# Attention with rounded weights: turning the probabilities one step later, and the query deviations ahead of the normalisation on GpSimd

## The diff under test

GpSimd makes the deviations of the queries before it scales the weights of the step. The turn of the weights, their copy to SBUF and the product with the values move from the step of their quad to the one behind it, and the turn now stands first in TensorE's step, ahead of the turn of the queries. The copy of the values' output, the rounding, the output product and the addition follow one step later each, and the pipeline has one step more. The eight fillers near the end move with the last turn.

```diff
--- before.py
+++ after.py
@@ -2795,7 +2795,7 @@
 
         def steps(one):
 
-            for t in range(N + LAG + 4):
+            for t in range(N + LAG + 5):
                 one(t, t - LAG)
 
         with nc.Block() as block:
@@ -2862,10 +2862,10 @@
 
                 def one(t, n):
                     b, i = divmod(t, NQ)
+                    if 1 <= t <= N:
+                        query_rstd(t - 1)
                     if 0 <= n < N:
                         normalise(n)
-                    if 1 <= t <= N:
-                        query_rstd(t - 1)
                     if keys_at(t):
                         key_rstd(t)
                     if t < N and t % 2:
@@ -2970,8 +2970,8 @@
 
                 def one(t, n):
                     b, i = divmod(t, NQ)
-                    if n >= 4 and (n - 4) % NQ == NQ - 1:
-                        add((n - 4) // NQ)
+                    if n >= 5 and (n - 5) % NQ == NQ - 1:
+                        add((n - 5) // NQ)
                     if 1 <= t <= N:
                         query_variance(t - 1)
                     if 0 <= n < N:
@@ -2980,9 +2980,9 @@
                         key_norm(t - 1)
                     if keys_at(t):
                         key_variance(t)
-                    if 0 <= n - 2 < N:
-                        clip_values(n - 2)
-                        round_values(n - 2)
+                    if 0 <= n - 3 < N:
+                        clip_values(n - 3)
+                        round_values(n - 3)
                     if 0 <= n + 1 < N:
                         maxima(n + 1)
                     if 1 <= t <= N and not on_act(t - 1):
@@ -3080,11 +3080,11 @@
                     if 2 <= t < N + 2:
                         copy_queries(t - 2)
                     if 0 <= n - 1 < N:
-                        copy_output(n - 1)
+                        copy_turned(n - 1)
+                    if 0 <= n - 2 < N:
+                        copy_output(n - 2)
                     if t < N and t % 2:
                         copy_values(t)
-                    if 0 <= n < N:
-                        copy_turned(n)
                     if 1 <= t <= N and on_act(t - 1):
                         query_norm(t - 1)
                     if keys_at(t - 1):
@@ -3197,6 +3197,11 @@
 
                 def one(t, n):
                     b, i = divmod(t, NQ)
+                    if n == N:
+                        pe.wait_ge(v_copied, N // 2)
+                        keep_busy(nc, G, psP[0][:, :, :], 8)
+                    if 0 <= n - 1 < N:
+                        turn(n - 1)
                     if t == 2:
                         keep_busy(nc, G, psT[:, :, :], 9)
                     if 2 <= t < N + 2:
@@ -3205,11 +3210,6 @@
                         keys_or_values(t)
                     if 0 <= n + 1 < N:
                         scores(n + 1)
-                    if n == N - 1:
-                        pe.wait_ge(v_copied, N // 2)
-                        keep_busy(nc, G, psP[0][:, :, :], 8)
-                    if 0 <= n < N:
-                        turn(n)
                     if t == 1:
                         keep_busy(nc, G, psT[:, :, :], 7)
                     if keys_at(t - 1):
@@ -3220,10 +3220,10 @@
                         queries(t)
                     if n > N:
                         keep_busy(nc, G, psP[0][:, :, :], 4)
-                    if 0 <= n - 3 < N:
-                        output(n - 3)
-                    if 0 <= n < N:
-                        values(n)
+                    if 0 <= n - 4 < N:
+                        output(n - 4)
+                    if 0 <= n - 1 < N:
+                        values(n - 1)
 
                 turn_inputs(0)
                 keep_busy(nc, G, psS[:, :, :], 16)
```

## What the kernel has to compute

```python
def _gqa(q, k, v):
    scale = 1.0 / np.sqrt(q.shape[-1])
    scores = jnp.einsum('bsghd,btgd->bghst', q, k) * scale
    p = jax.nn.softmax(scores, axis=-1)
    return jnp.einsum('bghst,btgd->bsghd', p, v)
ln_out = _ln(hidden_states, ln_w, ln_b)
q = _fp8_linear_pertensor(ln_out, wq, wq_scale, q_in_scale).reshape(b, s, g, hpg, d)
q = _ln(q, qln_w, qln_b)
k = _fp8_linear_pertensor(ln_out, wk, wk_scale, k_in_scale).reshape(b, s, g, d)
k = _ln(k, kln_w, kln_b)
v = _fp8_linear_pertensor(ln_out, wv, wv_scale, v_in_scale).reshape(b, s, g, d)
core = _gqa(q, k, v).reshape(b, s, nh * d)
...
xout = _gqa(qx, kx, vx).reshape(b, s, nh * d)
cat = jnp.concatenate([core, xout], axis=-1)
catq = _div_clamp_fp8(cat, proj_smooth)
return jnp.einsum('bsi,oi->bso', catq, wproj) * (proj_in_scale * proj_w_scale)
```

## The kernel as it stood

| | |
|---|---|
| time, median of 3 (lowest to highest) | 1773.34 us (1770.59 to 1778.77) |
| time of the profiled execution | 1777.32 us |
| its span | 1775.5 us |
| busy TensorE matmul | 1538.3 us, 87% |
| busy VectorE | 1301.0 us, 73% |
| busy ScalarE | 854.9 us, 48% |
| busy GpSimd | 608.7 us, 34% |
| stage of the change, first to last score and turn | 542.9 to 972.2 us |

### One profiled run, no edit

The page is one execution under the profiler, slowest core; times in us unless marked ns, Lnnn a source line. Parts: engine busy times, 40 slices in busy tenths (PEclk is TensorE's granted clock), DMA queues, the critical chain, the costliest instruction groups (busy, mean ns, idle before and its releaser), DMA issues. The chain is left out here.

```text
span 1775.5 us, 29487 instructions
## 1 busy us (share of the span) xinstructions
PE 1538.3 (87%) x9280; PEld 1132.8 (64%) x9322; DVE 1301.0 (73%) x3620; ACT 854.9 (48%) x2491; POOL 608.7 (34%) x734
## 2 busy tenths in 40 slices
PE   4999899895578888888888999999888999899994
PEld 3454344463246667666776687888775776788883
DVE  6779697798878899898988347576555444478877
ACT  3255485573546677667776132333331222345452
POOL 1100000675647778887875310111013001221000
PEclk9899999997689999999999999999999999899997
DMA  4356200200929100000000600000046332532200
GB/s 166 101 150 208 82 0 1 90 1 7 240 81 364 40 1 2 1 1 1 1 1 1 210 17 14 17 13 19 7 163 173 100 108 78 206 104 98 78 28 13
DMA packets 103401, 132.50 MB, mean 75 GB/s; under 512 B 13968, under 2 KB 88945, under 8 KB 99281
## 3 DMA queue, kind: packets, MB, share of 16 engines
q1 hardware_dynamic: 87488, 106.23, 18.7%
q0 software_dynamic: 8992, 18.23, 4.0%
q10 hardware_dynamic: 6768, 6.16, 1.0%
HBM read 85.75 MB, written 46.94 MB: 75 GB/s over the span
## 5 line engine op out<-in xcount | busy, mean ns | idle before, releaser
L309 POOL TENSOR_TENSOR g_next_rstd<-g_next_ve,g_minus_half 128x1 f32<-128x1 f32 (+3 forms) x14 | 10.7, 762 | 380.7 <-DVE g_next_ve L299 364.1
L2520 PE MATMUL l2fa_psQ<-l2fa_xT,l2f_home 128*128 128x128 f32 x1024 | 121.5, 277 | 0.0
L2520 PEld LDWEIGHTS l2fa_psQ<-l2fa_xT,l2f_home 128*128 128x128 f32 x1024 | 118.3, 194 | 2.4 <-DMA l2f_home<-in_L2f_kvT 1.1
L3026 ACT ACTIVATE l2x_probs<-l2x_psS,l2x_nmax 128x128 f32<-128x128 f32 x256 | 91.0, 375 | 13.7 <-DVE l2x_nmax L2945 13.6
L3319 POOL TENSOR_TENSOR route_rrms<-route_vrms,g_minus_half 128x1 f32<-128x1 f32 x8 | 5.7, 706 | 253.4 <-DVE route_vrms L3341 253.4
L2857 POOL TENSOR_TENSOR l2x_vsm<-l2x_vraw,l2x_smooth_row 128x512 f32<-128x512 f32 x64 | 91.7, 1432 | 0.0
L2848 POOL TENSOR_TENSOR l2x_probs<-l2x_probs,l2x_rtotal 128x512 f32<-128x512 f32 x64 | 66.6, 1041 | 70.3 <-DVE l2x_rtotal L2951 70.3
L3901 POOL DMA_INDIRECT routed_rows<-rows,route_slot_of x32 | 31.8, 995 | 148.7 <-DMA rows<-moe_yg 136.9
L1649 ACT ACTIVATE l2fa_probs<-l2fa_psS,l2fa_bias 128x128 f32<-128x128 f32 x128 | 45.3, 366 | 76.3 <-DVE l2fa_bias L1633 76.3
L3168 PEld LDWEIGHTS l2x_psS<-l2x_kT,l2x_qT 128*128 128x128 f32 x512 | 66.5, 193 | 22.9 <-issue 21.6
L1097 POOL TENSOR_TENSOR l1a_probs<-l1a_probs,l1a_rtotal 128x512 f32<-128x512 f32 x64 | 65.3, 1042 | 26.9 <-DVE l1a_rtotal L1135 26.9
(11 more groups left out here) (569 smaller groups left out, 4602.8 us busy)
## 6 DMA issues: line engine op xcount, KB each, us to landing
rows<-g_row SPq DMA_DIRECT2D x1, 18304.0 KB, 60.5
kT_ctx<-l0f_late SPq DMA_DIRECT2D x32, 256.0 KB, 2.4
v_ctx<-l0f_late SPq DMA_DIRECT2D x32, 256.0 KB, 2.4
l3a_kT<-kT_ctx SPq DMA_DIRECT2D x8, 1024.0 KB, 4.9
l3a_v<-v_ctx SPq DMA_DIRECT2D x8, 1024.0 KB, 4.8
l0f_wrow<-in_L_ffn_w SPq DMA_DIRECT2D x12, 512.0 KB, 4.5
moe_xg<-rows SPq DMA_DIRECT2D x47, 128.0 KB, 2.0
rows<-moe_yg ACTq DMA_DIRECT2D x47, 128.0 KB, 1.7
```

The costliest lines, as they stand in the source:

```text
L2520: last = nc.tensor.matmul(psQ[bank][:, j, :], w[:, c, h * HD:(h + 1) * HD], xT[u][:, c, :], start=(c == 0), stop=(c == KC - 1))
L3026: last = nc.scalar.activation(probs[:, n % 2, j, :], psS[:, j, :], ACT.Exp, bias=nmax[:, n % 2, j:j + 1], scale=1.0, accum_out=total[:, n ...
```

## A guess before measuring

The prediction took VectorE to bound the fifth attention stage: 15 to 20 us less from reduced VectorE idling, against 2 to 4 us of extra drain, net 14 us less, 1759 us, range 1742 to 1773.

## Timing with the edit

Run time went up by 4.9%.

The changed kernel took 1861.33 us (median of 4, 1860.47 to 1865.6) against 1772.72 us before: a ratio of 1.049, 95% interval 1.0469 to 1.0511, or 88.6 us more.

What follows compares the result with a forecast made beforehand.

Steps and rivals of the forecast that it cites:

- VectorE is the fullest engine and sets the end: Fifth attention stage, steady stretch: VectorE busy 48.97 of 54 us, TensorE 47.41, GpSimd 44.01; VectorE's regained time sets the end.
- The swap takes up to 1.04 us out of the chain to ScalarE's query normalisation: Odd head groups: GpSimd makes query deviations before the 1.04 us weight scaling, so ScalarE's normalisation and next exponentials start earlier.
- Of about 34 us of VectorE idle time in 324, 12 to 16 will go: Fifth attention stage: VectorE idles less, 4 to 5 per cent of the pace, 15 to 20 us over the stage.
- ScalarE's 54.2 us of waits for the turned weights are slack: Turning weights one step later removes this wait over 324 us; ScalarE is not full, so it counts only as slack.
- The extra step costs 2 to 4 us of drain: End of the stage's pipeline: one more group of four fillers of 0.379 us and the waits around it.
- TensorE, turning the weights first, is held 0.2 us more per step: No turning left to fill TensorE's gap before the keys; with longer drain 1785 us; slower by over 0.5%: chance 0.08.

## Looking back

### Why the prediction was wrong

The forecast was 14 us less, 1759 us; 88.6 us more were measured.

The main cause is the swap of two calls on GpSimd. Made ahead of the scaling of the weights, the query deviations push that 128x512 multiplication back by 1.3 to 1.9 us in the steps read, from VectorE's work on keys in PSUM to its five fp8 rounding instructions on 128x512 tiles in SBUF. A rounding instruction that started while such a multiplication ran did not end until GpSimd was done, and the five took 184.6 us in all instead of 114.4 us. With the swap alone the kernel took 1864.7 us; with the swap undone and the later turn kept, 1776.38 us beside 1774.58 us before; with the scaling of the weights replaced by a 128x4 power of the same length in the same place, 1791.58 us; with the scaling of the values replaced too, 1770.28 us.

Point by point:

- "VectorE is the fullest engine and sets the end": right, 48.97 of 54 us before and 48.79 of 54 us after. It is also why the loss was so large: 84.0 us of longer VectorE instructions became 88.6 us of time.
- "The swap takes up to 1.04 us out of the chain to ScalarE's query normalisation": this is the step that failed. It priced the swap by the wait that it shortens and put what the moved scaling would run beside at nothing, without a reason; it measured 88.6 us for the whole change and 90.1 us for the swap alone. Even the wait didn't shrink: ScalarE's query normalisation waited 21.1 us for GpSimd between 605 and 929 us, against 15.9 us before. The trace of the kernel before had a warning in the times of both engines: only 0.17 us lay between the end of the scaling (796.07) and the first rounding instruction (796.24), and where the scaling of the values did meet a rounding instruction, it took 1.54 us instead of 1.27 us.
- "Of about 34 us of VectorE idle time in 324, 12 to 16 will go": failed too, by size. Only 5.2 us of it was the wait for the softmax sums and 17.3 us the wait for the key product, which the prediction itself kept. The rest lies in gaps of a few hundredths of a microsecond behind instructions that depend on the one before (1.6 or 1.7 us in 48, in each such group), which the change doesn't touch. With the later turn alone VectorE's waits stayed at 17.1 and 6.4 us, and the pipeline gained 1.9 us. The 5.2 us did shrink where the deviations came first, to 1.7 us in the changed kernel, but that is small beside what it cost.
- "ScalarE's 54.2 us of waits for the turned weights are slack": right. The later turn removed them, though most of that time became a wait for GpSimd's deviations (58.5 us against 15.9 us), and with the later turn alone the time was the same within its interval.
- "The extra step costs 2 to 4 us of drain": right, 3.7 us, from 8.8 to 12.5 us between the last exponential and the last output product.
- "TensorE, turning the weights first, is held 0.2 us more per step": named as the strongest way to the other side, and not what happened. The later turn alone cost nothing within the interval. Its sum doesn't come out either: 64 steps of 0.2 us and a drain of 2 to 4 us on 1773 us give 1788 to 1790 us, not 1785 us. TensorE's lower clock in the changed kernel (0.91 against 1.00 between 605 and 929 us) went with its longer waits for VectorE; the swap alone, at 0.95, was as slow.

### What to carry to other kernels

Before moving a GpSimd instruction that streams a wide SBUF tile, look at what VectorE does in the slot that it moves to: beside VectorE work on PSUM it cost nothing here (the scaling kept its 1.04 us), beside 16-bit rounding on SBUF tiles it turned 0.29 us instructions into 1.1 to 1.3 us ones. Such a loss doesn't show as a wait: the blocked instruction is recorded as busy, so compare the mean duration of a group with its least one, before and after the change. Idle time of the fullest engine is worth only the waits that the change can reach; subtract those that stay and the small gaps between dependent instructions first.

### What the runs showed of the hardware

How long a GpSimd instruction is recorded to run doesn't tell how much it blocks. Beside a power over 128x4 elements of 1.01 us VectorE's 128x512 instructions kept their 0.29 us; beside a 128x512 multiplication of 1.04 us one took 1.07 us. The Trainium skill, "SBUF — State Buffer", section "Who interferes with whom", has the pair held for the whole instruction; read by recorded durations, that would have blocked VectorE beside the power too, since it also reads SBUF. The measurement decides: it did not. The power does take part, as it was itself held where it started behind a two-input rounding instruction: 1.29 us instead of 1.01 us, in six cases. No run here separates the size of the tile from the kind of operation.

Which engine is delayed goes by who starts first. VectorE was the one held where GpSimd had started 0.12 to 0.26 us earlier in the cases shown. Where VectorE's two-input instruction had started 0.02 us earlier, it kept its 0.42 us and GpSimd's scaling took 1.54 us instead of 1.27 us. Other work of VectorE was held as well: a float32 instruction with two SBUF tensors on the next input (L2713) averaged 1206 ns between 605 and 929 us of the changed kernel, against 485 ns before.
